# Attention masks of two layers: products with the probabilities on GpSimd in place of sums on TensorE, in six slots

## What was changed

In phases 2 to 7 (`capping`) the first six of the eight exp steps get no mask matmuls: the score matmul opens the bank itself. ScalarE exponentiates unmasked scores, and GpSimd multiplies the bits of the result, seen as int32, by 0 or 1 (`cap`), two 128x512 products for each step. The last two steps keep the additive mask. `times_v` waits for GpSimd in those phases, and its first two groups, the copy of the sums and their transposes come one step later (`late`). To treat queries without any key, TensorE counts masked keys (`count_keys`, two matmuls a phase), and VectorE opens empty rows, marks empty columns, makes `cap` and amends the additive mask; it also takes the copy of the spread queries to `q_stack` over from ScalarE. Four of the mask builds on GpSimd move to other steps. A small arithmetic test of the integer product at the start is left out of the diff below, but for its calls.

```diff
@@ -56,6 +56,7 @@
 STRIP = 32
 HH = HEADS // 2
 PAIR = 2 * S
+CAPPED = STEPS - 2
 
 
 def window(layer, tile):
@@ -117,6 +118,13 @@
         ident = sb("ident", [P, P])
         ident_r = sb("ident_r", [P, P], F32R)
         ident_b = sb("ident_b", [P, P], BF16)
+        ones_b = sb("ones_b", [P, P], BF16)
+        cap = sb("cap", [P, TT, S], I32)
+        empty_cols = sb("empty_cols", [P, S])
+        empty_rows = sb("empty_rows", [P, TT])
+        kept = cap[:, 0, 0:EXPERTS]
+        unit = cap[:, 1, 0:EXPERTS]
+        moved = empty_cols[:, 0:EXPERTS]
 
         spread_two = {"q": sb("spread_q_high", [P, GROUPS, P], F32R), "k": sb("spread_k_high", [P, GROUPS, P], F32R)}
         spread_one = {"q": sb("spread_q_low", [P, GROUPS, P], F32R), "k": sb("spread_k_low", [P, GROUPS, P], F32R)}
...
@@ -290,7 +303,23 @@
 
             return (x_loaded[n % LANES], 16) if n < LANES and kind == 0 else (x_new[n % LANES], 2 * (n // LANES) + kind)
 
-        mask_steps = {(0, 0): 1, (1, 2): 2, (1, 7): 3, (2, 2): 4, (2, 7): 5, (3, 2): 6, (4, 2): 7}
+        mask_steps = {(0, 0): 1, (1, 2): 2, (1, 7): 3, (2, 0): 4, (2, 8): 5, (3, 8): 6, (4, 8): 7}
+
+        def capping(n):
+
+            return LAG <= n < 2 * LANES
+
+        def caps_before(n):
+
+            return sum(CAPPED for m in range(n) if capping(m))
+
+        def late(n):
+
+            return capping(n)
+
+        def count_bank(n):
+
+            return ybank[:, 0:S] if filling(n - 1) else ybank[:, S:2 * S]
 
         def masks_for(n):
 
@@ -422,6 +451,17 @@
                         pool.tensor_scalar(mask[b][o][:, :, :], mask_in[i % 2], 0.0, -BIG,
                                            ALU.is_equal, ALU.mult).then_inc(mask_made, 1)
 
+                def cap_probs(n, s):
+
+                    k = STEPS * n + s
+                    pool.wait_ge(exp_done, k + 1)
+                    if s == 0:
+                        pool.wait_ge(cap_made, n - LAG + 1)
+                    for j in range(2):
+                        p = probs[:, k % PROBS, j, :, :].bitcast(I32)
+                        last = pool.tensor_tensor(p, p, cap[:, :, :], ALU.mult)
+                    last.then_inc(capped, 1)
+
                 def rstd(ln, n):
                     pool.wait_ge(ln.aggr_done, TT * (n + 1))
                     pool.tensor_scalar(ln.var_eps[:, :], ln.mean_var[:, :, 1], EPS, None, ALU.add)\
...
@@ -534,14 +575,18 @@
                                 pool.tensor_scalar(bo[l][:, :], bo[l][:, :], tanh_g[:, l:l + 1], None, ALU.mult)\
                                     .then_inc(bo_scaled, 1)
                             pool.wait_ge(bo_scaled, 3)
-                        if a is not None and s == 6:
-                            residual_with_bias(a)
                         if s == 5 and nxt is not None:
                             rstd(an, nxt)
                         if s == 6 and prev is not None:
                             rstd(fn, prev)
+                        if a is not None and capping(a) and 2 <= s < CAPPED + 2:
+                            cap_probs(a, s - 2)
+                        if a is not None and s == 6:
+                            residual_with_bias(a)
                         if slot == 0 and s == 6:
                             make_decay()
+                            pool.wait_ge(unit_made, 2)
+                            pool.tensor_tensor(kept, x[0][:, 0, 0:EXPERTS].bitcast(I32), unit, ALU.mult).then_inc(bits_kept, 1)
 
 
             @block.tensor
@@ -640,27 +685,35 @@
                 def exp_scores(n, s):
                     layer, b = n // LANES, n % LANES
                     pe.wait_ge(ident_made, 4)
+                    open_bank = capping(n) and s < CAPPED
                     if layer < 2:
-                        pe.wait_ge(mask_made, masks_for(n))
+                        if capping(n):
+                            pe.wait_ge(mask_opened, n - LAG + 1)
+                        else:
+                            pe.wait_ge(mask_made, masks_for(n))
                     else:
                         pe.wait_ge(decay_made, 1)
                     if n or s:
                         pe.wait_ge(exp_done, STEPS * n + s)
-                    for j in range(2):
-                        score_bias(mm, sexp[:, j, :], b, layer)
+                    if not open_bank:
+                        for j in range(2):
+                            score_bias(mm, sexp[:, j, :], b, layer)
                     pe.wait_ge(qm_ready, GROUPS * n + s // 2 + 1)
                     for t in range(TT):
                         for j in range(2):
                             h = 2 * s + j
                             last = mm(sexp[:, j, t * S:(t + 1) * S], k_stack[strip(h), n % 2, h // GH, t * P:(t + 1) * P],
-                                      qm_stack[strip(h), h // GH % 2, :], start=False, stop=(t == TT - 1),
+                                      qm_stack[strip(h), h // GH % 2, :], start=open_bank and t == 0, stop=(t == TT - 1),
                                       skip_group_check=True)
                     last.then_inc(exp_psum, 1)
 
                 def times_v(n, g):
 
                     layer = n // LANES
-                    pe.wait_ge(exp_done, STEPS * n + 2 * g + 2)
+                    if capping(n) and 2 * g < CAPPED:
+                        pe.wait_ge(capped, caps_before(n) + 2 * g + 2)
+                    else:
+                        pe.wait_ge(exp_done, STEPS * n + 2 * g + 2)
                     if g == 0:
                         pe.wait_ge(v_ready, n + 1)
                         pe.wait_ge(v_zeroed, 2)
@@ -745,6 +798,8 @@
                         pe.wait_ge(y_acc, done)
                     elif n:
                         pe.wait_ge(x_new[(n - 1) % LANES], 2 * ((n - 1) // LANES) + 2)
+                    if e == EXPERTS - 1 and capping(n + LAG + 1):
+                        count_keys(n + LAG + 1)
                     for t in range(TT):
                         o = ybank[:, t * D:(t + 1) * D]
                         if layer == 2:
@@ -771,6 +826,16 @@
                                   start=True, stop=True)
                     last.then_inc(bias_psum, 1)
 
+                def count_keys(n):
+
+                    pe.wait_ge(ident_made, 5)
+                    pe.wait_ge(mask_made, masks_for(n))
+                    if filling(n - 1):
+                        pe.wait_ge(qm_ready, GROUPS * n - 1)
+                    for t in range(TT):
+                        last = mm(count_bank(n), ones_b[:, :], mask[n % LANES][1][:, t, :], start=(t == 0), stop=(t == TT - 1))
+                    last.then_inc(keys_counted, 1)
+
                 def sum_step(slot, s):
 
                     a, _, _, prev = phases(slot)
@@ -778,9 +843,9 @@
                         times_v(prev, GROUPS - 1)
                     if prev is not None and s == 1:
                         turn_sums(prev, 1)
-                    if a is not None and s in (4, 6):
-                        times_v(a, s // 2 - 2)
-                    if a is not None and s == 7:
+                    if a is not None and s - late(a) in (4, 6):
+                        times_v(a, (s - late(a)) // 2 - 2)
+                    if a is not None and s == 7 + late(a):
                         turn_sums(a, 0)
 
                 kv_project(0)
@@ -802,6 +867,8 @@
                                 max_scores(a, 0)
                             if s % 2 and s + 1 < STEPS:
                                 max_scores(a, s + 1)
+                            if s == STEPS and capping(nxt):
+                                count_keys(nxt)
                             if s % 2 == 0 and 2 <= s <= STEPS:
                                 turn_max(a, s // 2 - 1)
                             if s % 2 == 0 and s < STEPS:
@@ -974,7 +1041,7 @@
                         if slot == 0 and s == 4:
                             act.wait_ge(w_small, SMALL)
                             act.activation(tanh_g[:, :], gates[:, :], ACT.Tanh).then_inc(tanh_made, 1)
-                        if a is not None and s == 3 + HH // 2:
+                        if a is not None and s == 3 + HH // 2 + late(a):
                             copy_sums(a, 0)
 
                         glu = f is not None and f // LANES == 2 and s <= STEPS
@@ -997,7 +1064,7 @@
                         gated_next = prev is not None and prev // LANES == 2
                         if gated_next and s == STEPS + 1:
                             exp_logits(prev)
-                        if nxt is not None and s == STEPS + 1:
+                        if nxt is not None and s == STEPS + 1 and not capping(nxt):
                             copy_q_stack(nxt)
                         if prev is not None and s == STEPS + 1 and not gated_next:
                             exp_logits(prev)
@@ -1083,7 +1150,10 @@
 
                     layer, b = n // LANES, n % LANES
                     if s == 0:
```

(72 more changed lines are left out.)

## The program it belongs to

```python
# layer 0; layer 1 has no biases and its own mask
scores = jnp.einsum('bhqd,bhkd->bhqk', qh, kh) / jnp.sqrt(jnp.float32(D_K))
scores = jnp.where(mask[:, None] == 0, jnp.float32(-1000000000.0), scores)
attn = jax.nn.softmax(scores, axis=-1)
ctx = jnp.einsum('bhqk,bhkd->bhqd', attn, vh)
...
hid = jax.nn.relu(jnp.einsum('bsh,ehf->bsef', h, W1))      # experts of layer 0
expert_out = jnp.einsum('bsef,efh->bseh', hid, W2)          # two of eight weighted
```

## The kernel as it stood

| what | value |
|---|---|
| time, median of 3 | 799.37 us (799.29 to 799.38) |
| profiled execution | 796.2 us, span 794.5 us |
| TensorE matmul busy | 738.6 us, 93% |
| VectorE busy | 521.3 us, 66% |
| ScalarE busy | 398.3 us, 50% |
| GpSimd busy | 104.1 us, 13% |
| chain that ended last | PE 81%, DVE 10%, issue 4%, ACT 3% |
| 180 to 230 us (slots 4 and 5) | PE 48.90, DVE 32.23, ACT 23.16, POOL 1.89 of 50.00 us |
| granted TensorE clock, mean | 0.981 |

### Profiler output for the unedited kernel

How to read it: one execution, slowest core, us unless ns; L and a number is a source line. 1 busy time by engine, 2 the same in 40 slices (tenths; PEclk the granted TensorE clock), 3 DMA queues, 4 the chain that set the end, 5 groups by cost and what they waited for, 6 DMA issues and landing times.

```text
span 794.5 us, 17744 instructions
## 1 busy us (share of the span) xinstructions
PE 738.6 (93%) x6288; PEld 606.0 (76%) x6320; DVE 521.3 (66%) x2338; ACT 398.3 (50%) x739; POOL 104.1 (13%) x166
## 2 busy tenths in 40 slices
PE   4888999999999999999999998898999999999997
PEld 3454877878878788787888886666666788897987
DVE  6687666666577665755556559898989865654232
ACT  1444445454445667677676753433342454555443
POOL 6496132020000000000010100000000001000000
PEclk9778999999999999999999999999999999999999
DMA  5626401000001140000000001100000000000000
GB/s 158 194 67 167 109 28 54 2 2 1 2 2 41 54 120 2 2 1 1 1 2 1 2 2 41 40 1 2 1 2 1 1 2 1 8 2 9 1 8 7
DMA packets 22294, 22.70 MB, mean 29 GB/s; under 512 B 3248, under 2 KB 16064, under 8 KB 22208
## 3 DMA queue, kind: packets, MB, share of 16 engines
q1 hardware_dynamic: 22208, 21.57, 9.8%
HBM read 21.04 MB, written 0.52 MB: 27 GB/s over the span
## 4 chain that ended last, share of the span: by engine, by line
PE 81%; DVE 10%; issue 4%; ACT 3%; SPq 0%; DMA 0%; ACTq 0%; DVEq 0%
PE ybank L550 25%; PE hbank L550 22%; PE smax L550 13%; PE sexp L550 11%; PE cbank L550 7%; DVE smax L1095 2%; PE cbank L685 2%; DVE qm_stack L1115 1%; DVE acc L1250 1%; ACT probs L905 1%; DVE q_lo L1036 1%; DVE up_lo L1121 1%; DVE row_max L1095 1%; DVE gelu_t L1230 1%; PE smax L569 0%
## 5 line engine op out<-in xcount | busy, mean ns | idle before, releaser
L905 ACT ACTIVATE probs<-sexp 128x1024 f32<-128x1024 f32 x96 | 98.4, 1025 | 118.4 <-PE sexp L550 118.0
L943 ACT ACTIVATE hidden<-hbank,hid_bias 128x256 f32<-128x256 f32 x256 | 100.5, 475 | 75.4 <-PE hbank L550 75.2
L550 PE MATMUL ybank<-down_a,hidden 128*128 128x128 f32 x1024 | 129.4, 279 | 1.6 <-DVE acc L1250 1.6
L550 PEld LDWEIGHTS ybank<-down_a,hidden 128*128 128x128 f32 x1024 | 119.3, 192 | 8.1 <-issue 2.3
L1095 DVE CUSTOM_DVE_ANT_0 smax<-smax,mask 128x256 f32<-128x256 f32 x224 | 88.2, 455 | 53.1 <-PE smax L550 47.9
L550 PE MATMUL hbank<-normed_hi,up_hi 128*128 128x256 f32 x384 | 116.3, 303 | 1.4 <-ACT hidden L943 1.3
L550 PE MATMUL hbank<-normed_lo,up_hi 128*128 128x256 f32 x384 | 107.8, 281 | 0.0
L550 PE MATMUL hbank<-normed_hi,up_lo 128*128 128x256 f32 x384 | 107.7, 281 | 0.0
L1250 DVE SCALAR_TENSOR_TENSOR acc<-ybank,gate_use,acc 128x128 f32<-128x128 f32 x224 | 67.9, 345 | 50.6 <-PE ybank L550 50.2
L550 PEld LDWEIGHTS hbank<-normed_hi,up_hi 128*128 128x128 f32 x384 | 72.4, 189 | 9.3 <-issue 6.6
L550 PE MATMUL smax<-k_stack,q_stack 32*128 32x256 f32 x480 | 61.3, 329 | 18.6 <-DVE qm_stack L1115 14.0
(11 more groups left out here) (204 smaller groups left out, 1289.8 us busy)
## 6 DMA issues: line engine op xcount, KB each, us to landing
up_in<-in_up_w SPq DMA_DIRECT2D x24, 256.0 KB, 2.6
pre_act<-in_mask SPq DMA_DIRECT2D x16, 256.0 KB, 2.9
glu_w<-in_glu_w SPq DMA_DIRECT2D x3, 512.0 KB, 5.6
x<-in_x SPq DMA_DIRECT2D x4, 128.0 KB, 4.1
ctx_t<-in_ctx_t SPq DMA_DIRECT2D x4, 128.0 KB, 4.0
out<-x SPq DMA_DIRECT2D x4, 128.0 KB, 1.8
wk<-in_wk SPq DMA_DIRECT2D x4, 64.0 KB, 2.8
wv<-in_wv SPq DMA_DIRECT2D x4, 64.0 KB, 2.6
```

What stands on the lines that cost most here:

```text
L550: return nc.tensor.matmul(o, lhs, rhs, **kw)
L905: last = act.activation(probs[:, k % PROBS, :, :, :].rearrange("p j t n -> p (j t n)"), sexp[:, :, :].rearrange("p j n -> p (j n)"), ACT.Exp)
L943: last = act.activation(hidden[:, done % 2, 2 * u + c, :], hbank[:, u, c * S:(c + 1) * S], func, bias=hid_bias[layer][:, e, 2 * u + c:2 * ...
```

## On the chip

The kernel now needs 2.1% more time.

The changed kernel takes 816.64 us (median of 4 runs, 815.92 to 816.96) where the kernel before took 799.38 us beside it: a ratio of 1.0214, 95% interval 1.0196 to 1.0231, 17.3 us more. 787 to 805 us had been forecast.

What follows compares the result with a forecast made beforehand. TensorE, busy 98% of the time, was taken to set the pace in slots 2 to 7. The sum 16.6 - 3.6 - 4.2 - 0.8 - 1.8 - 2 gave about 4 us less: 795.3 us, range 787 to 805 us.

Steps and rivals of the forecast that it cites:

- the odd steps: Slots 2 to 7, 18 odd steps: without the mask pair, about 0.2 us of wait for VectorE's maximum sum each, 3.6 us.
- 36 pairs of mask matmuls: TensorE, slots 2 to 7: removed pairs are on the path, 0.46 us gained for each, 16.6 us in all.
- GpSimd's products should not bind: GpSimd, slots 2 to 7: a step's products need 2.5 to 3.9 us of the step's 4.8 us.
- The named way to the other side: Integer products over 2.4 us each; GpSimd falls behind, times_v and exponentials wait in six slots, about 812 us; slower overall 0.26.
- The late copy of the sums: Step 8: sums copied behind q delay TensorE; 4.2 us over four slots, about 0.8 us in slots 6 and 7 together.
- Key counts and VectorE's new work: Key counts with type changes cost some 1.8 us; VectorE's query copy and empty columns near the slot's end 2 us.

## Review

### Why the prediction was wrong

**The main cause was not in the sum at all.** The forecast was about 4 us less, from slots 2 to 7 alone, and took the small test of the integer product at the start for free. That test made the kernel slower: VectorE stood 12.0 us at the start of slot 1 for a 0.21 us product that GpSimd's list had behind 24 us of decay constants, and TensorE and ScalarE stood with it. With the test alone put into the kernel before, it took 811.11 us in place of 799.19, and slot 1 was 12.5 us longer; with the product moved ahead of the constants and nothing else altered, the changed kernel took 806.74 us (801.52 to 810.33) in place of 816.64. About 10 to 12 of the 17.3 us are this wait. An instruction's price is small here; its place in an in-order list behind long work is what cost.

**Too little was taken back for the odd steps.** The forecast valued 36 pairs of mask matmuls at 0.46 us each, 16.6 us, and gave back 0.2 us in each of the 18 odd steps, where the pair hides VectorE's sum of the maximum. Left out of the kernel before, the 18 even pairs gave 8.6 us in slots 2 to 7, about as valued (8.3 us), but the 18 odd ones 1.25 us where 4.7 us were forecast; together 9.8 us. Not 0.2 but 0.39 of the 0.46 us comes back. In those steps TensorE starts the next scores 0.15 us after VectorE has the sum, before the change as after it (196.58 after 196.43 us, and 215.92 after 215.77 us), whether mask matmuls fill the time until then or not.

**"GpSimd's products should not bind" was right for TensorE and wrong for VectorE.** The products took 1.31 us, within the 1.3 to 2.0 us assumed, and no idle time of TensorE ended by one. The named way to the other side, a product of over 2.4 us, did not occur; that its 812 us lie near the result is chance. What the forecast had not in it is that VectorE's small instructions on SBUF stand while a GpSimd product runs: the two 128x8 steps of the split maximum, which lie on TensorE's path, took up to 0.80 and 1.22 us in place of 0.18 each, and both were held in 12 of 25 places. Without the products slots 2 to 7 were 5.7 us shorter than in the changed kernel. TensorE's waits for the second of the two steps, 3.5 us in the changed kernel, were gone with the products; the rest of the 5.7 us was not traced to single waits.

**The late copy of the sums was priced about right.** The forecast put 1.05 us on each of slots 2 to 5 and 0.8 us on slots 6 and 7, because the transposes of the sums wait for ScalarE's copy behind the one of q. In the kernel with the early product, ScalarE's copy of the sums was put ahead of its copies of k and q. Three of these slots gained 1.2 to 1.4 us each, slots 2 to 7 together 5.1 us, and the kernel took 800.84 us in place of 806.74.

**Key counts and VectorE's new work** had been put at 3.8 us, without a measured duration behind either term. By difference it is less: the changed kernel without its products and test wait has slots 2 to 7 at 4.2 us under those of before; the missing masks account for 9.8 of it and the late sums take back about 5.1, which leaves 0.5 us for the rest. Taken from the kernel with the sums first (1.9 under before, 5.7 of products) it is 2.2 us, but that kernel's trace has a granted clock of 0.50 for some 3 us in these slots, which the kernel before has not. The pieces need not add exactly, so 0.5 to 2.2 us is all that can be said.

In slots 2 to 7, then, 9.8 us of gain met 5.7 us from the products, about 5 us from the late sums and a remainder, and these slots came out 1.5 us longer. With the wait on the test gone and the sums copied first, the kernel is at 1.0022 of the one before (1.0007 to 1.0037), still no gain.

What stays open: the medians of the kernels without the wait lie 3.5 to 5 us above what slots 2 to 7 alone would give. Part of it is seen: slot 1, where the new work of VectorE and TensorE begins, took 35.8 to 36.7 us in them and 34.3 before. Not all of that need be the new work, as a kernel whose slot 1 has the work of before took 35.2 us there, at a granted clock of 0.50 for a longer time. The rest was not settled. The first two slots vary from execution to execution, and the kernel with the early product spread from 801.52 to 810.33 us in four runs, so a difference to its median is known to a few us only; the slots, cut from traces, are the better measure here.

### What to carry to other kernels

Price each new wait by where the awaited instruction stands in its engine's in-order list, not by its own length: a 0.21 us product behind 24 us of other work cost 12 us. Before counting removed matmuls as gain, ask in each place which wait ends last there; half of the removed pairs did little but fill the time of a VectorE step. And an "idle" GpSimd is not free to give elementwise work to, if VectorE has short SBUF instructions on the critical path.

### What the runs showed of the hardware that was not expected

VectorE's 128x8 `tensor_scalar` and `scalar_tensor_tensor` on SBUF stood until the running GpSimd `tensor_tensor` was over, up to 1.2 us for work of 0.18 us; the 128x512 bf16 subtraction in SBUF took 1.79 us in place of 0.69 us. Instructions of VectorE with an input in PSUM kept their times (128x128 accumulation: 0.34 us on average before and after). Beside GpSimd's mask build, a `tensor_scalar` of two operations, the same small instructions could keep their times:

```profile
85.03 0.17 DVE L1215 TENSOR_SCALAR max_parts<-row_max 128x8 fp32r<-128x8 f32 x1
85.24 0.18 DVE L1217 SCALAR_TENSOR_TENSOR max_parts<-row_max,max_parts 128x8 fp32r<-128x8 f32 x1
```
```profile
82.19 3.95 POOL L451 TENSOR_SCALAR mask<-pre_act 128x512 bf16<-128x512 int32 x2
```

That is not so in every place. In the trace of before, the first of them started with such a build at 63.16 us and took 0.63 us, while the second, behind it, took its usual time:

```profile
63.16 0.63 DVE L1106 TENSOR_SCALAR max_parts<-row_max 128x8 fp32r<-128x8 f32 x1
63.83 0.17 DVE L1108 SCALAR_TENSOR_TENSOR max_parts<-row_max,max_parts 128x8 fp32r<-128x8 f32 x1
```

What decides it, no run here shows.

And a stretch of 12 us without matmuls added little by the clock. The granted clock was 0.50 for some 20 us of work behind the wait, and for about as long with the product early and no such wait; in the kernel before it was 0.50 for some 14 us of slot 1. The changed kernel's lag behind the one before grew by only 0.7 us from the end of the wait to the end of the slot.
